# Cross-attention in a decoder layer: context products in two blocks a group, eight exponential buffers, maximum products over all 128 rows

## The chip, the cores and the metric

One NeuronCore of a Trainium2 chip. The time is device microseconds (us) of one launch. Lower is better.

## The reference

One pre-norm decoder layer on 4 sequences of 256 tokens, width 256, all in float32. Three sublayers, each added to its input: self-attention with one head, cross-attention with 16 heads on a context of 1601 positions of width 64, and a mixture of 16 experts, two a token, with a shared expert. The part that matters here is the cross-attention:

```
q_big  = einsum('bshk,hkq->bshq', (layernorm(x) @ Wq.T) split in 16 heads, w_kc_q)
kv     = kv_c * cos + rotate_half(kv_c) * sin                # 1601 x 64 per sequence
q_r    = einsum('bshq,hqr->bhsr', q_big, W_qr)
k_r    = einsum('bld,hdr->bhlr', kv, W_kr)
attn   = softmax(einsum('bhsr,bhlr->bhsl', q_r, k_r))        # 16 heads x 256 x 1601
ctx    = einsum('bhsl,bld->bhsd', attn, kv)                  # 64 numbers a query
out    = (ctx through w_kc_kv and Wo)
```

After it, `h = silu(x Wg) * (x Wu)` and `h Wdown` for the two experts of each token.

## The kernel before, in words

The program has a block of instructions for each engine; the engines run their lists in order and meet only in semaphores. A prologue does the self-attention and folds the query and key weights, so that queries meet the 64 numbers of a context position directly. Then comes the loop that this change is about, then the experts.

**The loop.** The work of the cross-attention is cut into G = 16 groups (4 sequences of 4 units of 4 heads); a group has 1024 queries (columns) and KT = 13 tiles of 128 context positions (the last has 65). TensorE's list is written by two loops, `for g`, `for kt` (L741). At each (g, kt) it issues:

- `scores(g, kt)` (L469): for each half of 512 queries a product with `kcat` (L479) and one with `khs` (L482), both into one PSUM bank. Before a half starts, it waits for the exponential of the same half of the tile before (L476), as there is one bank for each half.
- `context(n)` (L485), the product of exponentials and values (L494), 64 output rows for each half, in rows 0 to 63 and 64 to 127 of one bank. The trace shows each of these float32 products as two instructions for each half, four in all. One at kt 0 (the last tile of the group before), and two at each even kt from 2 on.
- `max_chunk(g + 1, i)` (L514): the maximum over keys is needed ahead of the exponentials, so the scores of the next group's high query parts are computed a first time for their maximum. `CHUNKS` (L338) says how many of the 16 chunks stand at each kt. A chunk is two products of 64 contraction rows and 402 columns: L524 with rows 0 to 63 of `Q1` and `kcat`, L526 with rows 64 to 127. It waits until the chunk two before it has been read (`s_mrd`).
- at kt 2 `add_up` (L533) with the softmax's sums, 64 output rows as well; at kt 12 a transpose of the maxima and the queries of the group after next (L510); in single groups key transposes (kt 5 and 8), the output projection of a finished sequence (kt 7 and 9) and router products.

ScalarE (L1096) takes the two exponentials of each tile (L975) into one of four buffers `probs`, and beside them the context (L1002, kt 0), two steps on the sums (L1009 and L1010, kt 3) and the queries' high parts (L983, kt 12). VectorE (L1545) reduces each chunk (L1359), adds up exponentials of the tiles 0, 1, 5, 9, 12 (L1382, L1385), subtracts the queries' low parts (L1343, kt 12) and forms reciprocals (L1392, kt 4). GpSimd adds the other tiles (L1234, L1238) and combines both sums (L1244), for which `add_up` waits. SyncE's queue holds the loads; the down weights of all 16 experts (`wdn`, 4 MB, L407) are loaded ahead of the loop into columns of `big` that the loop leaves alone, and are read first at L917, behind it.

What L479 streams against holds the keys' high part in one half of the 128 rows and their low part in the other; `Q1` holds the queries' high part in both halves. So L524 and L526 see high parts only, each of its own half of the keys.

Of the kernel before, what the change touches and what calls it, by code (L numbers as in the profile page):

```python
# [58 lines left out]
def build(nc, x, ctxk, rope, wqk, wv, bqk, bv, bout, wout, wq, wkcq, wqr, wkr, wkckv, wo, gate, wsgu, wsdn, wgu, wdn, late_c, blank, consts, out):  # L59
# [4 lines left out]
    with es:  # L64
# [47 lines left out]
        probs = part(8192, 12288, a=4)  # L112
# [1654 lines left out]
```

## Time and profile before

| | us |
|---|---|
| runs, lowest, median, highest of 3 | 819.80, 825.71, 827.92 |
| profiled execution | 828.19 |
| its span, first to last instruction | 826.4 |

The rows below are of the profiled execution. In a timeline the columns are start, length, engine, line, operation, what it writes and reads, and in brackets the idle time before it and what ended it. PE is TensorE's matmuls, PEld its weight loads, DVE VectorE, ACT ScalarE, POOL GpSimd. Matmuls are pipelined, their ends are modelled; the step from start to start is what counts.

### The profile page before, as it was taken

The page shows a single profiled execution, that of the slowest core. Times are in us where ns is not written, and L with a number is a line of the kernel's source. Part 1 is how long each engine was busy: PE and PEld are TensorE (multiplying, and loading weights), DVE is VectorE, ACT ScalarE, POOL GpSimd, SP SyncE. Part 2 cuts the span into 40 slices and gives each one's busy share as a digit, 9 for nine tenths or more (in the row PEclk, how much of TensorE's full clock was granted, in tenths as well). Part 3 has the DMA queues.
Part 4 walks back from the last instruction along what each step waited for, and adds up shares of the span by engine and source line. Part 5 has one row for each costly group of instructions (what it writes and reads, how often), then busy time and mean ns, then how long its engine had stood idle before and what let it go on. Part 6 is the DMA issues. An engine that isn't in the chain of part 4 may idle for free.

```text
span 826.4 us, 10495 instructions
## 1 busy us (share of the span) xinstructions
PE 793.6 (96%) x3586; PEld 437.8 (53%) x3586; DVE 498.6 (60%) x747; ACT 389.4 (47%) x788; POOL 433.2 (52%) x226
## 2 busy tenths in 40 slices
PE   6999899999999999999999999999998999999996
PEld 4778544444444544444554444445443444767774
DVE  4246666767668387766767876676687643522224
ACT  3333245555554356554526655453455454324442
POOL 5100049638575656657566866636385777213431
PEclk9997899999999999999999999999999999999999
DMA  9520062030211022030600000000000005233315
GB/s 297 141 103 1 1 274 103 1 103 1 103 63 61 27 78 103 0 104 1 219 1 27 14 6 2 1 1 1 7 14 7 1 1 216 115 105 108 103 61 176
DMA packets 15589, 56.85 MB, mean 69 GB/s; under 512 B 2609, under 2 KB 9265, under 8 KB 14737
## 3 DMA queue, kind: packets, MB, share of 16 engines
q1 hardware_dynamic: 13280, 50.00, 18.0%
q0 software_dynamic: 2256, 6.18, 2.0%
q8 instruction: 30, 0.49, 0.3%
q14 instruction: 23, 0.18, 0.1%
HBM read 48.88 MB, written 26.12 MB: 91 GB/s over the span
## 4 chain that ended last, share of the span: by engine, by line
PE 90%; DVE 5%; ACT 3%; issue 1%; DMA 1%; SPq 0%; POOL 0%; ACTq 0%; DVEq 0%
PE ps L494 23%; PE ps L479 15%; PE ps L482 11%; PE ps L524 9%; PE ps L894 4%; PE ps L510 4%; PE ps L680 4%; PE ps L917 3%; DVE mxp L1359 2%; PE ps L584 2%; PE ps L538 2%; PE ps L811 1%; ACT big L975 1%; PE ps L656 1%; PE ps L843 1%
## 5 line engine op out<-in xcount | busy, mean ns | idle before, releaser
L975 ACT ACTIVATE big<-ps 128x512 f32<-128x512 f32 (+1 forms) x416 | 225.5, 593 | 232.1 <-PE ps L482 229.0
L1359 DVE TENSOR_REDUCE mxp<-ps 128x1 f32<-128x804 f32 x256 | 246.6, 991 | 127.2 <-PE ps L526 126.6
L1238 POOL TENSOR_TENSOR big<-big 128x1024 f32<-128x1024 f32 x96 | 248.5, 2588 | 70.0 <-ACT big L975 64.5
L494 PE MATMUL ps<-big,kvn 128*64 128x512 f32 (+1 forms) x832 | 203.0, 606 | 0.0
L479 PE MATMUL ps<-arr 128*128 128x512 f32 (+1 forms) x416 | 186.5, 448 | 6.3 <-ACT big L975 6.3
L482 PE MATMUL ps<-arr 128*128 128x512 f32 (+1 forms) x416 | 164.7, 396 | 0.2 <-DMA arr<-mrow 0.2
L1234 POOL TENSOR_TENSOR big<-big 128x1024 f32<-128x1024 f32 x16 | 38.1, 2381 | 209.7 <-ACT big L975 209.7
L479 PEld LDWEIGHTS ps<-arr 128*128 128x128 f32 (+1 forms) x416 | 76.6, 184 | 77.9 <-ACT big L975 39.0
L494 PEld LDWEIGHTS ps<-big,kvn 128*64 128x64 f32 (+1 forms) x832 | 49.8, 136 | 95.4 <-issue 77.4
L524 PEld LDWEIGHTS ps<-arr 64*128 64x128 f32 x256 | 42.0, 187 | 107.9 <-issue 78.1
L524 PE MATMUL ps<-arr 64*128 64x402 f32 x256 | 95.1, 420 | 3.6 <-ACT arr L983 1.8
L526 PE MATMUL ps<-arr 64*128 64x402 f32 x256 | 95.2, 420 | 0.0
L1385 DVE TENSOR_TENSOR big<-big 128x1024 f32<-128x1024 f32 (+1 forms) x47 | 78.6, 1673 | 9.4 <-ACT big L975 9.4
L482 PEld LDWEIGHTS ps<-arr 128*128 128x128 f32 (+1 forms) x416 | 77.2, 186 | 9.3 <-DMA arr<-mrow 0.9
L1299 POOL DMA_INDIRECT placed_y<-big x31 | 30.0, 968 | 58.8 <-ACT big L1148 58.5
L983 ACT ACTIVATE arr<-ps 64x512 fp32r<-64x512 f32 x64 | 37.8, 591 | 27.0 <-PE ps L510 26.5
L1659 DVE COPY big<-ps 128x256 f32<-128x256 f32 x31 | 13.2, 425 | 53.1 <-PE ps L905 53.1
L894 PE MATMUL ps<-wgu_sb,big 128*128 x124 | 41.9, 460 | 0.3 <-ACT big L1136 0.3
L526 PEld LDWEIGHTS ps<-arr 64*128 64x128 f32 x256 | 42.0, 187 | 0.0
L1244 POOL TENSOR_TENSOR big<-big 128x1024 f32<-128x1024 f32 x15 | 35.7, 2378 | 8.2 <-DVE big L1385 8.1
L1343 DVE TENSOR_TENSOR arr<-ps,arr 64x512 fp32r<-64x512 f32 x32 | 22.0, 688 | 28.6 <-ACT arr L983 28.4
L510 PE MATMUL ps<-hT,A_sb 128*128 128x256 f32 x128 | 32.2, 396 | 0.7 <-ACT hT L1038 0.7
(202 smaller groups left out, 838.4 us busy)
## 6 DMA issues: line engine op xcount, KB each, us to landing
sorted_x<-in_blank SPq DMA_DIRECT2D x16, 1032.0 KB, 7.0
wgu_sb<-in_wgu SPq DMA_DIRECT2D x1, 5632.0 KB, 17.4
big<-in_wdn SPq DMA_DIRECT2D x1, 4096.0 KB, 12.4
big<-sorted_x SPq DMA_DIRECT2D x31, 129.0 KB, 2.1
big<-in_wq SPq DMA_DIRECT2D x4, 512.0 KB, 17.3
big<-in_wo SPq DMA_DIRECT2D x4, 512.0 KB, 5.4
big<-placed_y SPq DMA_DIRECT2D x4, 512.0 KB, 5.6
sorted_x<-in_blank SPq DMA_DIRECT2D x1, 1935.0 KB, 13.9
```

Of the source, the lines that this page charges most:

```text
L479: mm(ps[0:m, half, :], kcat[:, b % 2, kt * P:kt * P + m], Q1[:, g % 2, cols], start=True, stop=False)
L482: mm(ps[0:m, half, :], khs[:, b % 2, kt * P:kt * P + m], Q2[:, g % 2, cols], start=False, stop=True).then_inc(s_sc, 1)
L494: last = mm(ps[64 * r:64 * r + 64, 2, :], kvn[0:m, (g // UNITS) % 2, kt, :], probs[0:m, n % 4, r * 512:r * 512 + 512], start=kt == 0, stop ...
L510: last = mm(ps[:, 6, t * S:(t + 1) * S], A_sb[:, k, u * 256 + t * P:u * 256 + (t + 1) * P], hT[:, k, b * S:(b + 1) * S], start=k == 0, sto ...
L524: mm(ps[:, 4 + 2 * (c % 2), 0:CW], Q1[0:64, g % 2, t * P:(t + 1) * P], kcat[0:64, b2, at:at + CW], start=True, stop=True)
L526: mm(ps[:, 5 + 2 * (c % 2), 0:CW], Q1[64:128, g % 2, t * P:(t + 1) * P], kcat[64:128, b2, SPLIT + at:SPLIT + at + CW], start=True, stop=Tr ...
L894: last = mm(ps[:, 4 + t % 2, 0:2 * I], xT[:, t % 3, k * P:(k + 1) * P], wgu_sb[:, bass.ds(experts[t] * (KD * 2 * I) + k * 2 * I, 2 * I)], ...
L975: acts(probs[0:m, n % 4, half * 512:half * 512 + 512], ps[0:m, half, :], ACT.Exp).then_inc(s_exp, 1)
L1234: nc.gpsimd.tensor_tensor(accP, probs[:, (KT * g + ON_POOL[0]) % 4, :], probs[:, n % 4, :], ALU.add).then_inc(s_addP, 1)
L1238: nc.gpsimd.tensor_tensor(accP, accP, probs[:, n % 4, :], ALU.add).then_inc(s_addP, 1)
L1359: V.reduce_max(mxp[:, t, half:half + 1], ps[:, 4 + 2 * half:6 + 2 * half, 0:CW], AX.XY).then_inc(s_mrd, 1)
L1385: V.tensor_tensor(a[0:m], a[0:m], probs[0:m, n % 4, :], ALU.add).then_inc(s_addD, 1)
```

## The change

Three things. First, `context` is issued in two blocks a group: the first 7 tiles at kt 7, and the last 6 at kt 0 of the next group (`CONTEXTS`). The exponentials have eight buffers in place of four; the four new ones take the columns of the last eight experts' down weights. These are loaded (`wdn_rest`) behind the loop. VectorE's additions move to the same places (`ADDS_AT`): tiles 0, 1 and 5 at kt 7, tiles 9 and 12 at kt 0 of the next group, ahead of the chunks there. Second, a maximum chunk is two products over all 128 rows, so of high and low key parts, each 402 columns. Third, the chunks stand elsewhere: two at kt 0, one at each of kt 1 to 6, one ahead of the context block at kt 7 and two behind it, then 1, 2, 2 and none at kt 11 and 12.

```diff
-        probs = part(8192, 12288, a=4)
+        prob_bufs = [big[:, at:at + 1024] for at in (8192, 9216, 10240, 11264, 20992, 22016, 23040, 24064)]
...
+        WDN_EARLY = 20992 - 16896
...
-        CHUNKS = (1, 2, 1, 2, 1, 2, 1, 2, 1, 2, 1, 0, 0)
+        CHUNKS = (2, 1, 1, 1, 1, 1, 1, 2, 1, 2, 2, 0, 0)
+        AHEAD = {7: 1}
+        CONTEXTS = {0: (7, 13), 7: (0, 7)}
+        ADDS_AT = {0: (9, 12), 7: (1, 5)}
...
-                    load("wdn", wdn_sb, wdn)
+                    load("wdn", wdn_sb[:, 0:WDN_EARLY], wdn[:, 0:WDN_EARLY])
...
             load("wgu", wgu_sb[:, :], wgu)
+            sp.wait_ge(s_pv, KT * G)
+            sp.wait_ge(s_addP, ADDS_P * G)
+            sp.wait_ge(s_addD, ADDS_D * G - 1)
+            sp.wait_ge(s_sum, G)
+            load("wdn_rest", wdn_sb[:, WDN_EARLY:], wdn[:, WDN_EARLY:])
...
                 if i == 0:
                     pe.wait_ge(s_qhi, g + 1)
+                    if g < UNITS:
+                        evacuated(pe, ("K", 3))
+                    else:
+                        pe.wait_ge(s_klo, 4 * (g // UNITS))
...
-                mm(ps[:, 4 + 2 * (c % 2), 0:CW], Q1[0:64, g % 2, t * P:(t + 1) * P],
-                   kcat[0:64, b2, at:at + CW], start=True, stop=True)
-                mm(ps[:, 5 + 2 * (c % 2), 0:CW], Q1[64:128, g % 2, t * P:(t + 1) * P],
-                   kcat[64:128, b2, SPLIT + at:SPLIT + at + CW], start=True, stop=True).then_inc(s_mch, 1)
+                for part_of in range(2):
+                    lo = part_of * SPLIT + at
+                    last = mm(ps[:, 4 + 2 * (c % 2) + part_of, 0:CW], Q1[:, g % 2, t * P:(t + 1) * P],
+                              kcat[:, b2, lo:lo + CW], start=True, stop=True)
+                last.then_inc(s_mch, 1)
...
-                    if kt == 0 and g:
-                        context(KT * g - 1)
-                    elif kt and kt % 2 == 0:
-                        context(KT * g + kt - 2)
-                        context(KT * g + kt - 1)
+                    if g + 1 < G:
+                        for i in chunks_ahead(kt):
+                            max_chunk(g + 1, i)
+                    for n in contexts_at(g, kt):
+                        context(n)
...
                 if t == 0:
                     arrived(pe, "wdn")
+                    arrived(pe, "wdn_rest")
...
-                if n >= 4:
-                    act.wait_ge(s_pv, n - 3)
-                    g4, kt4 = divmod(n - 4, KT)
+                if n >= PR:
+                    act.wait_ge(s_pv, n - PR + 1)
+                    g4, kt4 = divmod(n - PR, KT)
...
                     if g + 1 < G:
+                        for i in chunks_ahead(kt):
+                            max_chunk(g + 1, i)
+                    if kt in ADDS_AT and (kt or g):
+                        for at in ADDS_AT[kt]:
+                            add_to_dve(g if kt else g - 1, at)
+                    if (g, kt) == (G - 1, KT - 1):
+                        add_to_dve(g, 9)
+                    if g + 1 < G:
                         for i in chunks_beside(kt):
                             max_chunk(g + 1, i)
-                    if kt in ON_DVE and KT * g + kt < KT * G - 1:
-                        add_to_dve(g, kt)
```

The order of instructions shows two places. TensorE in the middle of a group, before, from kt 6's two context products to the end of kt 7 (L494 are products of the contexts, L524 and L526 the halves of a chunk, L479 and L482 the scores):

```order
L494 MATMUL ps<-big,kvn 64x512 x4
L524 MATMUL ps<-arr 128x402
L526 MATMUL ps<-arr 128x402
L479 MATMUL ps<-arr 128x512
L482 MATMUL ps<-arr 128x512
L479 MATMUL ps<-arr 128x512
L482 MATMUL ps<-arr 128x512
L524 MATMUL ps<-arr 128x402
L526 MATMUL ps<-arr 128x402
L524 MATMUL ps<-arr 128x402
L526 MATMUL ps<-arr 128x402
```

The same engine now, from kt 6's chunk to the two chunks of kt 7 that stand behind the context block (lines of the changed file: L556 a chunk, L505 and L508 the scores, L520 the contexts):

```order
L556 MATMUL ps<-arr 128x402 x2
L505 MATMUL ps<-arr 128x512
L508 MATMUL ps<-arr 128x512
L505 MATMUL ps<-arr 128x512
L508 MATMUL ps<-arr 128x512
L556 MATMUL ps<-arr 128x402 x2
L520 MATMUL ps<-big,kvn 64x512 x14
L556 MATMUL ps<-arr 128x402 x4
```

Seven context products stand together where two stood, and kt 6 has no other work behind its scores than one chunk.

VectorE over the border of two groups, before, from kt 12 to the reciprocals of kt 4 (L1371 the row of maxima, L1343 the low query parts, L1359 reduces a chunk, L1382 and L1385 add exponentials, L1392 begins the reciprocals):

```order
L1371 TENSOR_SCALAR mrow<-ps 8x128
L1385 TENSOR_TENSOR big<-big 65x1024
L1343 TENSOR_TENSOR arr<-ps,arr 64x512 x2
L1359 TENSOR_REDUCE mxp<-ps 128x1 x3
L1382 TENSOR_TENSOR big<-big 128x1024
L1359 TENSOR_REDUCE mxp<-ps 128x1 x3
L1392 TENSOR_TENSOR big<-big,ps 128x512
```

And now (L1403, L1375, L1417, L1391 and L1424 are the same operations in the changed file):

```order
L1403 TENSOR_SCALAR mrow<-ps 8x128
L1375 TENSOR_TENSOR arr<-ps,arr 64x512 x2
L1417 TENSOR_TENSOR big<-big 128x1024
L1417 TENSOR_TENSOR big<-big 65x1024
L1391 TENSOR_REDUCE mxp<-ps 128x1 x5
L1424 TENSOR_TENSOR big<-big,ps 128x512
```

Both late additions of a group now stand between the low query parts and the first chunk's reduction.

## Rows read from the trace of the kernel before

**Rows 1.** The page, busy time of the engines, share of the span, instructions.

```profile
PE 793.6 (96%) x3586; PEld 437.8 (53%) x3586; DVE 498.6 (60%) x747; ACT 389.4 (47%) x788; POOL 433.2 (52%) x226
```

**Rows 2.** The page, chain of work that ended last, by engine.

```profile
PE 90%; DVE 5%; ACT 3%; issue 1%; DMA 1%; SPq 0%; POOL 0%; ACTq 0%; DVEq 0%
```

**Rows 3.** Windows: length, busy PE, PEld, DVE, ACT, POOL, granted clock, DMA.

```profile
207.07:242.08 35.01, 34.70 (x151) 15.99 (x149) 24.13 (x26) 18.08 (x34) 22.15 (x10) 1.00 0.17 61
...
660.12:693.27 33.15, 31.63 (x129) 13.43 (x130) 15.28 (x17) 17.30 (x37) 26.00 (x14) 1.00 0.08 23
```

**Rows 4.** Timeline of TensorE, around a pair of context products.

```profile
299.79 0.39 PE L482 MATMUL ps<-arr 128*128 128x512 f32 x1
300.11 1.94 PE L494 MATMUL ps<-big,kvn 128*64 128x512 f32 x8
301.98 0.44 PE L524 MATMUL ps<-arr 64*128 64x402 f32 x1
...
302.36 0.50 PE L479 MATMUL ps<-arr 128*128 128x512 f32 x1
302.70 0.40 PE L482 MATMUL ps<-arr 128*128 128x512 f32 x1
```

**Rows 5.** Timeline of all engines, a kt with two chunks.

```profile
327.76 0.39 PE L479 MATMUL ps<-arr 128*128 128x512 f32 x1
327.76 0.19 PEld L482 LDWEIGHTS ps<-arr 128*128 128x128 f32 x1
327.99 0.39 PE L482 MATMUL ps<-arr 128*128 128x512 f32 x1
...
328.31 0.45 PE L524 MATMUL ps<-arr 64*128 64x402 f32 x1
...
328.60 0.34 PE L524 MATMUL ps<-arr 64*128 64x402 f32 x1
...
328.88 0.50 PE L479 MATMUL ps<-arr 128*128 128x512 f32 x1
...
329.21 0.39 PE L482 MATMUL ps<-arr 128*128 128x512 f32 x1
```

**Rows 6.** Timeline of all engines, last group, kt 1 and 2.

```profile
663.28 1.08 PE L494 MATMUL ps<-big,kvn 65*64 65x512 f32 x4
...
664.29 0.50 PE L479 MATMUL ps<-arr 128*128 128x512 f32 x1
...
664.62 0.39 PE L482 MATMUL ps<-arr 128*128 128x512 f32 x1
...
665.14 1.09 ACT L975 ACTIVATE big<-ps 128x512 f32<-128x512 f32 x2
...
665.79 0.50 PE L479 MATMUL ps<-arr 128*128 128x512 f32 x1 [0.31 <-ACT big L975]
```

**Rows 7.** Timeline of ScalarE at kt 3 of a group.

```profile
333.96 1.08 ACT L975 ACTIVATE big<-ps 128x512 f32<-128x512 f32 x2 [3.15 <-PE ps L482]
334.93 0.61 ACT L1009 ACTIVATE big<-ps 128x512 f32<-128x512 f32 x1
...
336.11 1.06 ACT L975 ACTIVATE big<-ps 128x512 f32<-128x512 f32 x2
```

**Rows 8.** Timeline of VectorE over a border of groups.

```profile
321.78 2.48 DVE L1385 TENSOR_TENSOR big<-big 65x1024 f32<-65x1024 f32 x1 [0.31 <-ACT big L975]
325.35 1.39 DVE L1343 TENSOR_TENSOR arr<-ps,arr 64x512 fp32r<-64x512 f32 x2 [1.10 <-ACT arr L983]
...
328.80 1.90 DVE L1359 TENSOR_REDUCE mxp<-ps 128x1 f32<-128x804 f32 x2 [0.50 <-PE ps L526]
330.62 1.22 DVE L1382 TENSOR_TENSOR big<-big 128x1024 f32<-128x1024 f32 x1
```

**Rows 9.** The page, DMA issues: KB each, us to landing.

```profile
big<-in_wdn SPq DMA_DIRECT2D x1, 4096.0 KB, 12.4
```

**Rows 10.** Line L917, the experts' down products: length ns, first and last start.

```profile
L917 PE MATMUL ps<-big x124: 379/379/422, 735.1 to 807.3; 128*128 x124
```

More of the change, by code:

```diff
@@ L111, in build, with probs_of @@
         ctxn = part(0, 8192, a=G)
-        probs = part(8192, 12288, a=4)
+        prob_bufs = [big[:, at:at + 1024] for at in (8192, 9216, 10240, 11264, 20992, 22016, 23040, 24064)]
+        PR = len(prob_bufs)
+        def probs_of(n):
+            return prob_bufs[n % PR]
         accD = part(12288, 14336, a=2)
@@ L200, in build @@
         ld_ctx = sem("ld_ctx")
-        for n in ("wdn", "wsgu", "wsdn", "late", "wgu", "blank"):
+        for n in ("wdn", "wdn_rest", "wsgu", "wsdn", "late", "wgu", "blank"):
             loads[n] = sem("ld_" + n)
@@ L337, in scatters @@
             return g > 2 * UNITS and g % UNITS == 1 and kt in SCATTER_AT
-        CHUNKS = (1, 2, 1, 2, 1, 2, 1, 2, 1, 2, 1, 0, 0)
+        CHUNKS = (2, 1, 1, 1, 1, 1, 1, 2, 1, 2, 2, 0, 0)
+        AHEAD = {7: 1}
+        CONTEXTS = {0: (7, 13), 7: (0, 7)}
+        ADDS_AT = {0: (9, 12), 7: (1, 5)}
         KPREP_AT = {(1, 5): 0, (1, 8): 1, (2, 5): 2, (2, 8): 3}
-        assert sum(CHUNKS) == NCHUNK
+        assert sum(CHUNKS) + sum(AHEAD.values()) == NCHUNK
         def projects(g):
@@ L345, in chunks_beside, with chunks_ahead, contexts_at @@
         def chunks_beside(kt):
-            return range(sum(CHUNKS[:kt]), sum(CHUNKS[:kt + 1]))
+            lo = sum(CHUNKS[:kt]) + sum(n for at, n in AHEAD.items() if at <= kt)
+            return range(lo, lo + CHUNKS[kt])
+        def chunks_ahead(kt):
+            lo = chunks_beside(kt).start
+            return range(lo - AHEAD.get(kt, 0), lo)
+        def contexts_at(g, kt):
+            lo, hi = CONTEXTS.get(kt, (0, 0))
+            if (g, kt) == (G - 1, KT - 1):
+                lo, hi = CONTEXTS[0][0], KT - 1
+            base = KT * (g if kt else g - 1)
+            return range(base + lo, base + hi) if base >= 0 else range(0)
         def prepares_keys(g, kt):
@@ L494, in context @@
                     last = mm(ps[64 * r:64 * r + 64, 2, :], kvn[0:m, (g // UNITS) % 2, kt, :],
-                              probs[0:m, n % 4, r * 512:r * 512 + 512], start=kt == 0, stop=kt == KT - 1)
+                              probs_of(n)[0:m, r * 512:r * 512 + 512], start=kt == 0, stop=kt == KT - 1)
                 last.then_inc(s_pv, 1)
@@ L548, in add_up_last @@
                 for r in range(2):
-                    mm(ps[64 * r:64 * r + 64, 3, :], ones64[0:LAST, :], probs[0:LAST, n % 4, r * 512:r * 512 + 512],
+                    mm(ps[64 * r:64 * r + 64, 3, :], ones64[0:LAST, :], probs_of(n)[0:LAST, r * 512:r * 512 + 512],
                        start=False, stop=False)
@@ L974, in exponentials @@
                     act.wait_ge(s_sc, 2 * n + half + 1)
-                    acts(probs[0:m, n % 4, half * 512:half * 512 + 512], ps[0:m, half, :], ACT.Exp).then_inc(s_exp, 1)
+                    acts(probs_of(n)[0:m, half * 512:half * 512 + 512], ps[0:m, half, :], ACT.Exp).then_inc(s_exp, 1)
             def query_high(g):
@@ L1233, in add_to_pool @@
                         pool.wait_ge(s_acc, g)
-                    nc.gpsimd.tensor_tensor(accP, probs[:, (KT * g + ON_POOL[0]) % 4, :], probs[:, n % 4, :],
+                    nc.gpsimd.tensor_tensor(accP, probs_of(KT * g + ON_POOL[0]), probs_of(n),
                                             ALU.add).then_inc(s_addP, 1)
@@ L1237, in add_to_pool @@
                     pool.wait_ge(s_addP, ADDS_P * g + at - 1)
-                    nc.gpsimd.tensor_tensor(accP, accP, probs[:, n % 4, :], ALU.add).then_inc(s_addP, 1)
+                    nc.gpsimd.tensor_tensor(accP, accP, probs_of(n), ALU.add).then_inc(s_addP, 1)
             def combine(g):
@@ L1381, in add_to_dve @@
                         dve.wait_ge(s_sum, g - 1)
-                    V.tensor_tensor(a, probs[:, (KT * g + ON_DVE[0]) % 4, :], probs[:, n % 4, :], ALU.add).then_inc(s_addD, 1)
+                    V.tensor_tensor(a, probs_of(KT * g + ON_DVE[0]), probs_of(n), ALU.add).then_inc(s_addD, 1)
                 else:
                     dve.wait_ge(s_addD, ADDS_D * g + at - 1)
-                    V.tensor_tensor(a[0:m], a[0:m], probs[0:m, n % 4, :], ALU.add).then_inc(s_addD, 1)
+                    V.tensor_tensor(a[0:m], a[0:m], probs_of(n)[0:m], ALU.add).then_inc(s_addD, 1)
             def reciprocal_sum(g):
```

1 line of the change is left out of this document (added).

## The prediction

> **What bounds the kernel now.** I read the busy times first: TensorE is busy for 96% of the span [rows 1]. Then the chain of waits, which runs 90% through TensorE [rows 2]. Then one ordinary group of the loop (no key transposes, no projection): 35.01 us, TensorE busy for 34.70 of them, VectorE for 24, ScalarE for 18, GpSimd for 22, at a granted clock of 1.00 [rows 3]. So in the loop TensorE waits for almost nothing, and a change in it is worth what it takes from TensorE's list, less the waits that it brings. Both are read from start to start in the timelines.
>
> *Steps on TensorE.* A score product follows the one before after 0.23 [rows 5], a tile's four take 0.92. After a product of another tile shape, or after a wait, the first step is 0.34 (302.36 to 302.70 [rows 4]), 0.11 more. Two context products take 1.87 from their start to the next instruction [rows 4], one takes 1.01 [rows 6]: 0.86 for each and 0.15 for the block. Entering costs 0.32 in place of 0.23 [rows 4], and the next full-array product has its 0.11: a block costs 0.09 + 0.15 + 0.11 = 0.35 whatever it holds. A single chunk behind a block costs 0.38 (301.98 to 302.36 [rows 4]). Two chunks among scores cost 0.09 + 0.29 + 0.28 + 0.10 = 0.76 (327.99 to 328.31, 328.60, 328.88, 329.21 [rows 5], the first and last less the plain 0.23).
>
> *The loop through ScalarE.* With only one bank for each half, the next tile's first half waits for this tile's first exponential. In the last group nothing else stands between, and the rows show what that costs: L482 at 664.62, the exponential at 665.14, the next tile's L479 at 665.79 [rows 6]. That is 0.52 + 0.65; with the step from L479 to L482 in front (0.23, or 0.33 after a wait) no tile can follow the one before in less than 1.40, and 1.50 once TensorE has waited. Before, the context products at every even kt and the two chunks at the odd ones hid this everywhere but at kt 12.
>
> **The change part by part.**
>
> *Chunks over 128 rows.* No row shows a full-array product of 402 columns. By its columns it takes 402/512 of 0.23 = 0.18; no weight load, 0.19 [rows 5], is shorter; at worst it takes the whole 0.23. I take 0.19, as the load is the nearer row. Sixteen chunks: 32 x 0.19 = 6.08. Before: six singles at 0.38 and five doubles at 0.76, 6.08. So the sum over chunks is unchanged; the pair ran side by side, but paid for it in shape changes.
>
> Here a page speaks against the change. Rows 5 show L482's weight load beginning at 327.76, in the same moment as the product before it, both on the full array. The Trainium skill, "TensorE: Matmul & The Clock Gate", Part 3, "The mechanism", says that LDWEIGHTS overlaps with in-flight matmuls only when the row group differs; by that the load's 0.11 would come on top of each of the 32 products. By the row it does not.
>
> *Contexts in two blocks.* Seven blocks a group before (kt 12, 0, 2, 4, 6, 8, 10), three now: kt 7, kt 0, and kt 2, where `add_up` loses its company. 4 x 0.35 = 1.40 saved, on the path.
>
> *What comes back as waits.* With one chunk a tile has 0.92 + 0.38 = 1.30 of work, under the 1.40 to 1.50 of the loop. An ordinary group, tile by tile (1.03 is 0.92 after a wait or a shape change):
> kt 0: 0.92 + 0.35 + 6 x 0.86 + 0.76 = 7.19.
> kt 1: 1.40. kt 2: 1.03 + 0.35 + 0.86 + 0.38 = 2.62. kt 3: 1.40.
> kt 4: 1.50, and 0.65 because ScalarE now does the sums' two steps while TensorE has nothing else: they put 1.18 between two exponentials (334.93 to 336.11 [rows 7]); the exponential of kt 4 starts 2.90 after kt 3's scores, TensorE goes on 0.65 later, at 3.55, in place of 2.90. 2.15.
> kt 5 and 6: 3.00. kt 7: 1.03 + 0.38 + 0.35 + 7 x 0.86 + 0.76 = 8.54. kt 8: 1.40. kt 9: 1.03 + 0.76 = 1.79.
> kt 10: 0.92 + 0.76, and a wait for VectorE: a reduction starts 0.49 after its chunk (328.31 to 328.80), the next 0.90 later, and frees its bank after 1.0 [rows 5, 8]; with two chunks at kt 9 and two at kt 10 that is about 2.4 against 1.87 of work, so 0.55 and the 0.11 behind it. 2.34.
> kt 11: 1.40 (no chunk). kt 12: 1.03 + 2.0 for the maxima's transpose and the queries.
> Sum 36.3. The same steps for the group before: 13 x 0.92 + 14 x 0.86 + 6.08 + 7 x 0.35 + 0.41 for the one wait + 2.0 = 34.9, measured 35.01. So an ordinary group grows by about 1.3: 1.4 saved, 2.7 lost.
>
> *The other groups.* Groups 1 to 14 have this shape. In three of them the output projection at kt 7 and 9 gives VectorE its time back (no 0.66): +0.65. In six, key transposes at kt 5 and 8 fill two waits of 0.19: +0.9. Five are ordinary. 5 x 1.3 + 3 x 0.65 + 6 x 0.9 = 13.9. Group 0 passes five context products on (4.3), has five blocks fewer (1.75) and some 2.0 of new waits: -4.0. The last group has no chunks, so nearly every tile takes 1.50: by the steps 36.7, against 31.3 before (33.15 [rows 3] without the 1.87 that belongs to kt 12 of group 14): +5.4. Together 13.9 - 4.0 + 5.4 = 15.3.
>
> *Costed at nothing.* The second half of the down weights: both loads behind the loop, 7.7 MB, take some 23 us at the 12.4 for 4 MB [rows 9]; the loop ends at 693 [rows 3], L917 first reads at 735.1 [rows 10]. Cover 42, so about 19 to spare; if it were gone, each us late is a us. SyncE's next wait, for the experts' table, ends later still. The half load ahead of the loop and the prologue's chunks (VectorE sets their pace, 0.90 each, against 0.38) change nothing. Eight buffers: an exponential waits for a context product and an addition eight tiles back; by the table these are done (contexts 0 to 6 at kt 7, first needed at kt 8). The late additions on VectorE, ahead of the chunks at kt 0: the low query parts end about 4.0 after the query projection (326.74 [rows 8], with two context blocks and one tile's scores between), the first chunk now stands some 6.4 behind it and its reduction 7.1, so there are 3.1. An addition takes 1.22 or 2.48 [rows 8]; GpSimd by then waits for this very sum, so I take 1.22, twice 2.44, which fits. At 2.48 it does not (rival 2). All 1.3 a group is thus net of a gain that is certain and waits that hang on one loop.
>
> The profiled execution took 828.19, of which 826.4 is span; it lies 2.5 above the median of 825.71. 828.2 + 15.3 = 843.5, in terms of the median 841. The steps are rounded to 0.01 and there are some 500 of them in each group; as the plain sum for before came out 0.1 under the measured group and other groups 0.4 above it by odd work that may hide waits, I take 1 off: 840.
>
> **The rivals.**
> 1. *TensorE hardly waits for ScalarE.* For: ScalarE is busy for 18 of 35 us. Against: it is not its load but the way there and back, and rows 6 show it. If the waits came to nothing, 14 x 1.4 saved, group 0 and the last +1: 825.7 - 18.6 = 807.
> 2. *The late additions hold up the chunks.* Place: VectorE at kt 0. Twice 2.48 ends 1.9 after the first chunk's reduction could start, and the third chunk waits for it. It decides from additions of 1.55 on. Price 1.9 + 0.11 a group, 14 groups, 28: 868. For: 2.48 stands in the row beside GpSimd's work. Against: GpSimd's last addition should be over by then.
> 3. *Waits of half the size*, for instance when the weight load behind a wait is hidden (0.11 at some eight places a group) and VectorE keeps up at kt 10 (0.55): 36.3 - 1.4 = 34.9, as before: about 827.
> 4. *Weight loads exposed.* 32 x 0.11 = 3.5 a group, 1.1 of it in waits that stand there anyway: 15 x 2.4 = 36 more, 876. The Trainium skill, in the section named above, would have it so; the row does not.
>
> **How the numbers follow.** About 1%, 8 us, is what a measurement of this kernel can tell from no change. Forecast, with its own range from 0.18 to 0.23 a product (-2 to +8) and a third of the waits either way: 832 to 852, chance 0.47; it lies over 834 in nearly all of it. Rival 1: 0.18. Rival 3: 0.22. Rival 2: 0.10. Rival 4: 0.03. Faster by over 1% is rival 1, 0.18; within 1% rival 3 and the forecast's low edge, 0.24; slower 0.58. The range reaches into rival 1 and towards rival 2, from 810 to 860.
>
> **What would show it.** Right: TensorE's L505 with idle time ended by ScalarE's exponentials at kt 2 to 8, some 100 times 0.1 to 0.7; 1.50 from tile to tile there; chunk products at 0.19; three shape changes a group; groups of 36. Wrong: single-chunk tiles at 1.30, or a group under 34.5. Rival 2 shows as a wait of about 2 at kt 1 on VectorE's reduction, rival 4 as a step of 0.30 inside a chunk.

## The result and the profile after

The changed kernel takes 849.89 us (median of 4, 848.19 to 852.46) against 824.3 (median of 4): ratio 1.0316, 95% interval 1.0252 to 1.0379. It is slower by 25.6, where 14 were forecast. Its profiled execution took 851.58 with a span of 849.8.

The page: busy times, and the chain by engine. TensorE's share of the chain fell from 90% to 77%, and ScalarE, VectorE and a DMA took over what it lost [rows 1, 2].

```profile
PE 796.1 (94%) x3586; PEld 486.9 (57%) x3586; DVE 536.9 (63%) x747; ACT 389.9 (46%) x788; POOL 424.3 (50%) x226
...
PE 77%; DVE 10%; ACT 6%; DMA 3%; issue 3%; SPq 0%; POOL 0%; ACTq 0%; DVEq 0%
```

Two windows, the same ordinary group as in [rows 3] and the last group with all its context products (which reaches further than the window in [rows 3]). The columns are those of [rows 3]. TensorE has 0.36 more work in the ordinary group and 1.0 more idle time; in the last one the granted clock is 0.92.

```profile
674.32:715.84 41.52, 37.23 (x141) 15.39 (x142) 19.67 (x18) 17.22 (x36) 27.70 (x15) 0.92 0.11 39
204.86:241.25 36.39, 35.06 (x150) 19.00 (x150) 26.77 (x26) 18.08 (x34) 21.29 (x9) 1.00 0.17 59
```

The waits of TensorE (us in total, times, longest). The kernel before had 6.3 in 21 times for the exponentials, 1.7 in 4 for the reductions of a chunk, and 0.2 for the row of maxima.

```profile
PE ps L505 <- ACT big L1007: 15.7, 36, 0.9
PE ps L556 <- DVE mxp L1391: 7.9, 19, 1.4
...
PE ps L508 <- DMA arr<-mrow: 4.4, 14, 1.5
```

The timeline of TensorE in that group, kt 4 to 6, where four score products and one chunk stand between two tiles. From 217.30 to 219.43 it is 2.13 (forecast 2.15), from there to 220.92 it is 1.49 (forecast 1.50), though this second wait has no mark of its own.

```profile
217.30 0.50 PE L505 MATMUL ps<-arr 128*128 128x512 f32 x1
...
218.35 0.53 PE L556 MATMUL ps<-arr 128*128 128x402 f32 x2
219.43 0.50 PE L505 MATMUL ps<-arr 128*128 128x512 f32 x1 [0.54 <-ACT big L1007]
...
220.92 0.50 PE L505 MATMUL ps<-arr 128*128 128x512 f32 x1
```

Read in this way from start to start (the first score product of each tile), an ordinary group of the changed kernel is, with the forecast under it:

| kt | 0 | 1 | 2 | 3 | 4 | 5 | 6 | 7 | 8 | 9 | 10 | 11 | 12 | sum |
|---|---|---|---|---|---|---|---|---|---|---|---|---|---|---|
| measured | 7.86 | 1.39 | 2.63 | 1.39 | 2.13 | 1.49 | 1.50 | 8.52 | 1.45 | 1.80 | 2.19 | 1.39 | 2.65 | 36.39 |
| forecast | 7.19 | 1.40 | 2.62 | 1.40 | 2.15 | 1.50 | 1.50 | 8.54 | 1.40 | 1.79 | 2.34 | 1.40 | 3.03 | 36.3 |

Eleven tiles lie within 0.15. Kt 0 is 0.67 too long, kt 12 0.38 too short. The border of the next group shows why, again on TensorE's timeline: the query projection (L536) is at once followed by scores, and L508, which adds the row of maxima, waits for the DMA that brings it. From L505 at 240.42 to L508 it is 0.82 in place of 0.34.

```profile
238.77 0.27 PE L562 MATMUL ps<-ident,mx 128*8 128x128 f32 x1
238.88 1.89 PE L536 MATMUL ps<-hT,A_sb 128*128 128x256 f32 x8
240.42 0.58 PE L505 MATMUL ps<-arr 128*128 128x512 f32 x1
241.24 0.50 PE L508 MATMUL ps<-arr 128*128 128x512 f32 x1 [0.23 <-DMA arr<-mrow]
...
242.13 5.37 PE L520 MATMUL ps<-big,kvn 128*64 128x512 f32 x24
247.43 1.01 PE L556 MATMUL ps<-arr 128*128 128x402 f32 x4
248.28 0.39 PE L505 MATMUL ps<-arr 128*128 128x512 f32 x1
```

VectorE's timeline at the same border: both late additions together take 2.54, and the reduction behind them waits 1.01 for its chunk, so they hold up nothing.

```profile
244.56 2.54 DVE L1417 TENSOR_TENSOR big<-big 128x1024 f32<-128x1024 f32 x2
248.11 1.90 DVE L1391 TENSOR_REDUCE mxp<-ps 128x1 f32<-128x804 f32 x2 [1.01 <-PE ps L556]
```

The last group, TensorE's timeline: the same wait is 1.47 here, and the block of six products behind it takes 6.89 in place of 5.37.

```profile
674.32 0.47 PE L505 MATMUL ps<-arr 128*128 128x512 f32 x1 [0.25 <-ACT big L1007]
676.26 0.50 PE L508 MATMUL ps<-arr 128*128 128x512 f32 x1 [1.47 <-DMA arr<-mrow]
...
677.27 6.89 PE L520 MATMUL ps<-big,kvn 128*64 128x512 f32 x24
```

In windows, the block's stretch has a granted clock of 0.77 (0.55 in its first 3.5, then 1.00), and a second one later in the group 0.52, about the lower of the two levels (1.2 of 2.4 GHz). TensorE had waited 0.91 for ScalarE at 691.37, ahead of that one. The kernel before has 1.00 from 139 to 660.

```profile
677.20:684.10 6.90, 6.90 (x26) 2.00 (x25) 4.05 (x4) 0.77 (x2) 2.88 (x2) 0.77 0.00 0
...
693.90:697.30 3.40, 3.40 (x8) 1.74 (x7) 3.26 (x3) 1.79 (x3) 3.40 (x3) 0.52 0.00 0
```

In groups 5, 9 and 13, kt 10 takes 3.2 to 4.0. VectorE's timeline in group 5: LayerNorm's Newton step (L1502 to L1508, two numbers a row) stands ahead of the reductions, and its first instruction takes 1.78 where the others take 0.16. The chunk at 316.70 waits 1.40 for the reductions behind it, and from 318.0 to 321.5 the granted clock is 0.58.

```profile
313.18 1.78 DVE L1502 TENSOR_TENSOR lnw<-lnw 128x2 f32<-128x2 f32 x1
314.99 0.16 DVE L1503 TENSOR_TENSOR lnw<-lnw 128x2 f32<-128x2 f32 x1
...
315.66 1.89 DVE L1391 TENSOR_REDUCE mxp<-ps 128x1 f32<-128x804 f32 x2
```

Where the time came from, from the starts of each group's first score product in the two profiled executions:

| part | forecast | measured |
|---|---|---|
| groups 1 to 14 without 5, 9, 13 | +10.8 | +13.2 |
| groups 5, 9, 13 | +3.1 | +8.7 |
| group 0 | -4.0 | -2.6 |
| last group and all behind it on TensorE | +5.4 | +10.2 |
| ahead of group 0's scores | 0 | -6.9 |
| sum | +15.3 | +22.5 |

(The spans differ by 23.4; the rest lies behind TensorE's last instruction.) The -6.9 is not the change's. The loop starts at 103.2 in the profile of the kernel before, 96.2 in that of the changed one, and between 95.3 and 99.4 in every experiment, whichever of the two kernels it was made from. In the profile of the kernel before the granted clock is 0.76 from 72.9 to 101.6; experiment 9, whose order is that of the kernel before, has 1.00 from 72 to 95. Without the -6.9 the parts sum to 29.4, more than the 25.6 between the medians: each of the two profiles is a single execution, and group 0 of the changed one has a low stretch of its own (0.64 from 93.2 to 106).

### The profile page after: what moved, and what is told of

It is laid out like the page before. It is cut to its first block, busy times and chain, and to the rows that moved or that the text cites. A ratio compares the mean times of both kernels' runs of the same rounds, so it can differ in the third digit from the quotient of the medians.

```text
span 849.8 us, 10493 instructions
## 1 busy us (share of the span) xinstructions
PE 796.1 (94%) x3586; PEld 486.9 (57%) x3586; DVE 536.9 (63%) x747; ACT 389.9 (46%) x788; POOL 424.3 (50%) x226
## 4 chain that ended last, share of the span: by engine, by line
PE 77%; DVE 10%; ACT 6%; DMA 3%; issue 3%; SPq 0%; POOL 0%; ACTq 0%; DVEq 0%
PE ps L520 20%; PE ps L505 10%; PE ps L556 10%; PE ps L508 9%; DVE mxp L1391 5%; PE ps L925 4%; ACT big L1007 4%; PE ps L711 3%; PE ps L949 3%; DMA arr<-mrow 3%; PE ps L569 2%; PE ps L615 2%; PE ps L842 1%; PE ps L874 1%; ACT big L1041 1%
## 5 line engine op out<-in xcount | busy, mean ns | idle before, releaser
L1391 DVE TENSOR_REDUCE mxp<-ps 128x1 f32<-128x804 f32 x256 | 244.3, 989 | 74.0 <-PE ps L556 72.5
L505 PE MATMUL ps<-arr 128*128 128x512 f32 (+1 forms) x416 | 184.1, 442 | 15.7 <-ACT big L1007 15.7
L520 PE MATMUL ps<-big,kvn 128*64 128x512 f32 (+1 forms) x832 | 187.2, 600 | 0.0
L508 PE MATMUL ps<-arr 128*128 128x512 f32 (+1 forms) x416 | 168.4, 405 | 4.4 <-DMA arr<-mrow 4.4
L556 PE MATMUL ps<-arr 128*128 128x402 f32 x512 | 138.1, 367 | 11.1 <-DVE mxp L1391 7.9
L556 PEld LDWEIGHTS ps<-arr 128*128 128x128 f32 x512 | 88.0, 189 | 72.7 <-issue 30.8
L520 PEld LDWEIGHTS ps<-big,kvn 128*64 128x64 f32 (+1 forms) x832 | 57.2, 138 | 112.4 <-issue 104.4
L505 PEld LDWEIGHTS ps<-arr 128*128 128x128 f32 (+1 forms) x416 | 77.6, 187 | 73.0 <-ACT big L1007 65.3
L1417 DVE TENSOR_TENSOR big<-big 128x1024 f32<-128x1024 f32 (+1 forms) x47 | 90.3, 1922 | 7.1 <-ACT big L1007 3.8
L508 PEld LDWEIGHTS ps<-arr 128*128 128x128 f32 (+1 forms) x416 | 78.3, 188 | 16.0 <-DMA arr<-mrow 10.5
L1276 POOL TENSOR_TENSOR big<-big 128x1024 f32<-128x1024 f32 x15 | 35.8, 2387 | 79.0 <-DVE big L1417 79.0
L1375 DVE TENSOR_TENSOR arr<-ps,arr 64x512 fp32r<-64x512 f32 x32 | 22.0, 688 | 62.1 <-ACT arr L1015 61.8
L1697 DVE COPY big<-ps 128x256 f32<-128x256 f32 x31 | 13.2, 425 | 53.2 <-PE ps L936 53.2
L1414 DVE TENSOR_TENSOR big<-big 128x1024 f32<-128x1024 f32 x16 | 36.8, 2298 | 0.0
L1034 ACT ACTIVATE big<-ps 128x512 f32<-128x512 f32 x16 | 9.6, 600 | 55.7 <-PE ps L520 55.7
L536 PE MATMUL ps<-hT,A_sb 128*128 128x256 f32 x128 | 32.3, 398 | 0.8 <-ACT hT L1070 0.8
```

What stands on the lines that cost most here:

```text
L505: mm(ps[0:m, half, :], kcat[:, b % 2, kt * P:kt * P + m], Q1[:, g % 2, cols], start=True, stop=False)
L508: mm(ps[0:m, half, :], khs[:, b % 2, kt * P:kt * P + m], Q2[:, g % 2, cols], start=False, stop=True).then_inc(s_sc, 1)
L556: last = mm(ps[:, 4 + 2 * (c % 2) + part_of, 0:CW], Q1[:, g % 2, t * P:(t + 1) * P], kcat[:, b2, lo:lo + CW], start=True, stop=True)
L1391: V.reduce_max(mxp[:, t, half:half + 1], ps[:, 4 + 2 * half:6 + 2 * half, 0:CW], AX.XY).then_inc(s_mrd, 1)
L1414: V.tensor_tensor(a, probs_of(KT * g + ON_DVE[0]), probs_of(n), ALU.add).then_inc(s_addD, 1)
L1417: V.tensor_tensor(a[0:m], a[0:m], probs_of(n)[0:m], ALU.add).then_inc(s_addD, 1)
```

## The experiments

The theory was that seven blocks are not mere cost: each is 0.35 of shape changes, but it also hides the way to ScalarE and back. The rivals were the form of the chunks, the late additions on VectorE, and the load. "Group" is an ordinary one (group 3), from start to start.

**1. The chunks alone** (in the kernel before).

```diff
...
-mm(ps[:, 4 + 2 * (c % 2), 0:CW], Q1[0:64, ...], kcat[0:64, ...])
-mm(ps[:, 5 + 2 * (c % 2), 0:CW], Q1[64:128, ...], kcat[64:128, ...])
+for part_of in range(2):
+    lo = part_of * SPLIT + at
+    last = mm(ps[:, 4 + 2 * (c % 2) + part_of, 0:CW], Q1[:, ...], kcat[:, b2, lo:lo + CW])
...
```

> The kernel before with one part of the change: a chunk is two products over all 128 rows; contexts, buffers, places of the chunks as before. Theory (the chunk form is neutral: 32 products of 0.19 against six singles of 0.38 and five doubles of 0.76, both 6.08 us a group): 824 us, within 4. Rival A (giving up the side by side pair costs the time): 835 to 850. Rival B (the pair's shape changes were the loss): 805 to 815. The step inside a chunk is 0.18 to 0.19 in the first case, 0.23 or 0.30 under A.

824.42, ratio 1.000 (0.9963 to 1.0036), group 35.11 against 35.01. TensorE's timeline (a tile's last score product, its chunks, the next tile) has four chunk products in 0.80, where the two pairs before took 0.76 over the plain steps. The form of the chunks makes no difference that the times can tell, and no weight load comes on top.

```profile
209.64 0.39 PE L482 MATMUL ps<-arr 128*128 128x512 f32 x1
209.87 0.96 PE L530 MATMUL ps<-arr 128*128 128x402 f32 x4
210.67 0.39 PE L479 MATMUL ps<-arr 128*128 128x512 f32 x1
```

**2. The block ahead of the border** (in the changed kernel: tiles 7 to 12 at kt 12 of their own group, behind the query projection).

```diff
-CONTEXTS = {0: (7, 13), 7: (0, 7)}
+CONTEXTS = {KT - 1: (7, 13), 7: (0, 7)}
...
```

> The changed kernel, with the block of tiles 7 to 12 issued at kt 12, behind the query projection and ahead of the next group's first scores, in place of behind them. Theory (at kt 0 the second score product waits for the row of maxima, whose DMA had 4 us of context products as cover before and has only the query projection now; 7.86 us at kt 0 against 7.19 by the steps): the wait on the DMA goes, kt 12 and kt 0 together lose 0.6 a group, with the last group's 1.5 some 10 us, to 840. Rival (another wait, on ScalarE's query parts or VectorE's late additions, ends in its place): 848 to 852.

839.0 (838.32 to 842.7), ratio 1.0186 (1.0129 to 1.0244); group 35.92. The waits of TensorE have no line for the row of maxima now; the two others stand as they were. The last group's granted clock is 1.00. So the order at the border of groups, with the wait that the forecast left out, is worth 10.9; groups 1 to 14 together fall by 8.2.

```profile
PE ps L505 <- ACT big L1007: 16.3, 38, 0.9
PE ps L556 <- DVE mxp L1391: 7.9, 19, 1.4
PE ps L623 <- DMA big<-in_wout: 6.9, 1, 6.9
PE ps L562 <- DVE mx L1397: 2.9, 3, 1.5
```

**3 and 4. Shorter exponentials**, in the changed kernel and in the one before: from the ninth tile on (there from the fifth) half the columns of each exponential are left out.

```diff
+w = 512 if n < PR else 256
-acts(probs_of(n)[0:m, half * 512:half * 512 + 512], ps[0:m, half, :], ACT.Exp)
+acts(probs_of(n)[0:m, half * 512:half * 512 + w], ps[0:m, half, 0:w], ACT.Exp)
```

> The changed kernel, where from the ninth tile on each exponential takes 256 of its 512 columns (half of the exponentials are left out). Theory (the way to ScalarE and back sets the pace of tiles with one chunk): an exponential gets some 0.25 shorter, the shortest tile goes from 1.40 to 1.50 down to 1.15 to 1.25, below the 1.30 of work; kt 1, 3 and 8 lose 0.1, kt 4 0.8, kt 5 and 6 0.2 each, kt 11 0.25, the last group ten times 0.25: 24 to 30 us, to 820 to 826. Rival (the waits are TensorE's own, or its clock): 843 or more.

> The kernel before with the same exponentials of 256 columns (half of them left out), as the control. Theory: only kt 12 of each group and the last group's odd tiles wait for ScalarE, 15 x 0.25 and 6 x 0.25: 5 us, to 819. If this one falls as far as the changed kernel, ScalarE's share of the loss is not shown.

The changed kernel fell to 831.62 (ratio 1.0088, 1.0054 to 1.0122), 18 less; kt 1, 3 and 11 went from 1.39 to 1.34, 1.29 and 1.18, kt 4 from 2.13 to 1.70, while kt 8 rose from 1.45 to 1.79. The kernel before stayed where it was, 826.24 (1.0027, 0.9991 to 1.0064). Two numbers missed: the changed kernel did not reach 820 to 826, and the control did not fall to 819: its 6.3 of waits for ScalarE went down to 0.2, but those for VectorE's reductions rose from 5.4 to 12.5. Still, the same edit takes 18 from the one and nothing from the other, and of the 25.6 between them 5.4 are left. Had the control fallen by its 6, the share that hangs on the exponentials would be some 12; so, as an estimate, 12 to 18 of the 25.6. In the list of the changed kernel with the edit, behind one wait for a load ahead of the loop, the first three are:

```profile
PE ps L556 <- DVE mxp L1392: 7.3, 19, 1.2
PE ps L508 <- DMA arr<-mrow: 5.0, 16, 1.7
PE ps L505 <- ACT big L1008: 5.0, 15, 0.6
```

**5. A chunk moved** (from experiment 2).

```diff
-CHUNKS = (2, 1, 1, 1, 1, 1, 1, 2, 1, 2, 2, 0, 0)
+CHUNKS = (2, 1, 2, 1, 1, 1, 1, 2, 1, 2, 1, 0, 0)
```

> The changed kernel with the block of tiles 7 to 12 ahead of the next group's scores (the earlier run of 839.0 us), and now one chunk pair taken from kt 10 and put to kt 2. Theory (at kt 10 two tiles with two chunks each stand in a row, so the chunk waits for VectorE's maxima of the one before; in groups 5, 9 and 13, where VectorE also works on LayerNorm, longer): kt 10 falls from 2.22 to about 1.40 us, kt 2 rises from 2.63 to about 3.0, so 0.4 to 0.6 us less in each ordinary group and 1.5 us less in each of groups 5, 9 and 13: some 10 us less, about 829 us. Rival (VectorE is short of time as a whole, so that the wait only goes to another tile): 836 to 840 us, with the wait of the chunk products for VectorE unchanged at about 8 us.

838.68, ratio 1.017 (1.0111 to 1.0229): a miss. Kt 10 fell to 1.39 and an ordinary group to 35.56, as expected, but group 5 grew by 2.6 and group 13 lost only 0.6. In group 5 the wait went to other tiles: kt 4 takes 3.91 and kt 12 9.72, where experiment 2 has 2.46 and 8.33.

**6. Three blocks** (from experiment 2; the sums' multiplication goes to kt 3 too).

```diff
-CHUNKS = (2, 1, 1, 1, 1, 1, 1, 2, 1, 2, 2, 0, 0)
-AHEAD = {7: 1}
-CONTEXTS = {KT - 1: (7, 13), 7: (0, 7)}
+CHUNKS = (2, 1, 2, 1, 1, 2, 1, 2, 1, 2, 1, 0, 0)
+AHEAD = {}
+CONTEXTS = {KT - 1: (7, 13), 3: (0, 3), 7: (3, 7)}
...
```

> The same order with the first block of context products cut in two: tiles 0 to 2 at kt 3, tiles 3 to 6 at kt 7, tiles 7 to 12 at kt 12; the multiplication of the two sums stands at kt 3 too, and the chunks are moved to suit. Theory (each block costs TensorE about 0.35 us, each tile without a block about 0.2 us of waiting for ScalarE, and the longer a row of tiles without a block, the more of them wait): three blocks whose products give ScalarE time to catch up make 34.4 us a group by the steps of the traces, against 35.9 with two blocks and 35.1 before: about 815 us (812 to 820). Rival (the cost of a block is larger than 0.35 us and the waits are what any order has): 839 us or more, a third block adding its price to the run with two.

854.12, ratio 1.038 (1.0321 to 1.0439): a clear miss, and the size of the rival. But its reason was not the rival's. TensorE waits 28.6 for VectorE's reductions now and 7.1 for the exponentials:

```profile
PE ps L556 <- DVE mxp L1391: 28.6, 31, 2.5
PE ps L505 <- ACT big L1007: 7.1, 25, 0.3
```

VectorE's timeline at kt 7: both additions, 3.05 and 3.22, stand ahead of the reductions at 234.03. A block of seven products (8.5) covered them; this one with its chunks takes 5.6, and kt 8 takes 3.25.

```profile
226.81 1.00 DVE L1391 TENSOR_REDUCE mxp<-ps 128x1 f32<-128x804 f32 x1 [0.22 <-PE ps L556]
227.73 3.05 DVE L1414 TENSOR_TENSOR big<-big 128x1024 f32<-128x1024 f32 x1
230.88 3.22 DVE L1417 TENSOR_TENSOR big<-big 128x1024 f32<-128x1024 f32 x1
234.03 2.79 DVE L1391 TENSOR_REDUCE mxp<-ps 128x1 f32<-128x804 f32 x3
```

**7. Thirteen blocks** (experiment 1 with one context product at every tile).

```diff
-if kt == 0 and g:
-    context(KT * g - 1)
-elif kt and kt % 2 == 0:
-    context(KT * g + kt - 2)
+if kt or g:
     context(KT * g + kt - 1)
```

> The kernel before with its chunks over all 128 rows, and one context product at each of the 13 tiles, instead of six pairs and a single one: 13 blocks a group instead of 7. Theory (a block costs about 0.35 us for the changes from score products to context products and back, whatever is in it): six more blocks are 2.1 us a group, less some 0.5 for the wait at kt 11 that a product now covers: about 1.6 us a group, 847 to 849 us against 824. Rival (what the blocks save is only waiting, and their changes of shape cost next to nothing): 818 to 824 us, as no tile is then without a product to cover its wait.

850.94, ratio 1.0342 (1.0281 to 1.0403); group 37.22 against 35.11 in experiment 1. The 2.1 looks like six times 0.35, but the tiles say otherwise. Each of kt 1 to 4 and 7 to 10, taken in pairs, has one block more, and each pair grows by 0.28 or 0.29. TensorE's timeline has that price: 0.32 into the block where 0.23 is the plain step, 1.01 for a product of 0.86, and 0.84 for four chunk products behind it, which take 0.80 among scores. Kt 5 and 6 grow by 1.21, as a chunk waits 0.63 for VectorE's reductions, which stand behind a step on the sums that takes 2.50 here and 0.81 in experiment 1. Kt 11 and 12 shrink by 0.25: the product at kt 11 hides the wait there, as expected. The time came out above 847 to 849, with TensorE's waits for VectorE's reductions up from 1.4 to 9.7.

```profile
211.97 0.39 PE L482 MATMUL ps<-arr 128*128 128x512 f32 x1
212.29 1.08 PE L494 MATMUL ps<-big,kvn 128*64 128x512 f32 x4
213.30 1.01 PE L530 MATMUL ps<-arr 128*128 128x402 f32 x4
214.14 0.40 PE L479 MATMUL ps<-arr 128*128 128x512 f32 x1
...
226.19 0.64 PE L530 MATMUL ps<-arr 128*128 128x402 f32 x2 [0.63 <-DVE mxp L1361]
```

**8. The additions apart** (from experiment 6).

```diff
-CHUNKS = (2, 1, 2, 1, 1, 2, 1, 2, 1, 2, 1, 0, 0)
-ADDS_AT = {0: (9, 12), 7: (1, 5)}
+CHUNKS = (2, 1, 2, 1, 1, 1, 2, 2, 1, 2, 1, 0, 0)
+ADDS_AT = {0: (9, 12), 3: (1,), 7: (5,)}
```

> The kernel with three blocks of context products (the run of 854.1 us), with VectorE's late additions taken apart: the addition for tile 1 stands at kt 3, beside the block of tiles 0 to 2, that for tile 5 alone at kt 7 (both stood at kt 7), and one chunk pair goes from kt 5 to kt 6. Theory (the run of 854.1 was slow because two additions of 3.1 us each stood ahead of the chunk maxima of kt 7 and only 5.6 us of block covered them, so that the chunks of kt 8 waited 1.85 us a group for VectorE; the price of the third block itself was small): kt 8 falls from 3.25 to about 1.40 us, kt 5 and kt 6 together from 3.95 to about 3.3, an ordinary group from 37.1 to about 34.7, 15 groups some 36 us: 815 to 826 us. Rival (VectorE has no room for the additions ahead of the chunks wherever they stand, and a third block costs more than it saves): 840 to 854 us, with the wait of the chunk products for VectorE still above 20 us in all.

826.21, ratio 1.003 (0.9996 to 1.0065), just above what was expected; group 34.67, kt 8 1.39. TensorE's wait for the reductions fell from 28.6 to 7.8. So experiment 6 was slow mostly by the place of two additions: of the 2.45 that an ordinary group lost, 1.86 are at kt 8, and most of the rest at kt 5 and 6, between which a chunk moved. What kept this one level with the kernel before were groups 5, 9 and 13, at 38.7 to 39.6 against 35.8 to 37.5.

**9. The load alone** (the kernel before with the last eight experts' down weights behind the loop, and the waits ahead of that load).

```diff
-load("wdn", wdn_sb, wdn)
+load("wdn", wdn_sb[:, 0:WDN_EARLY], wdn[:, 0:WDN_EARLY])
...
+load("wdn_rest", wdn_sb[:, WDN_EARLY:], wdn[:, WDN_EARLY:])
```

> The kernel before with one part of the change alone: the down weights of the last eight experts are loaded by a transfer of their own behind the loop, with the waits that the changed kernel has ahead of it. Theory (the transfer has some 19 us to spare before the first down product): 824 us, ratio 1.00, and no wait of TensorE for it. Rival (the transfer delays the reads of the sorted rows or the first down products by up to its own 12 to 14 us): 830 to 838 us.

823.03, ratio 1.0016 (0.9976 to 1.0057). No wait of TensorE for it; it costs nothing, as forecast.

**10. LayerNorm's steps earlier** (from experiment 8), and **11. the same Newton step in the changed kernel.**

```diff
-STATS_AT, AGGR_AT, ESTIMATE_AT, NEWTON_AT, SCALE_AT = 0, 2, 3, 8, (9, 10)
+STATS_AT, AGGR_AT, ESTIMATE_AT, NEWTON_AT, SCALE_AT = 2, 2, 3, 6, (9, 10)
```

(In 11 only the 8 becomes 6.)

> The kernel with three blocks and the additions apart (the run of 826.2 us, groups of 34.7), with VectorE's LayerNorm steps of groups 5, 9 and 13 moved beside the blocks: statistics from kt 0 to kt 2, the Newton step from kt 8 to kt 6. Theory (what the order with few blocks still loses to the kernel before lies in those three groups: 38.7 to 39.6 us against 35.8 to 37.6, from VectorE's steps standing ahead of the chunk maxima of kt 9 and kt 10, and from the clock drops that follow those waits): the three groups fall to about 35.3 us, 12 us in all: some 815 us, ratio 0.985 to 0.993. Rival (the steps only wait in another place, and the blocks at kt 3 and kt 7 grow or their chunks wait): 822 to 828 us, ratio 1.00.

> The changed kernel itself with one edit: the Newton step of groups 5, 9 and 13 moved from kt 8 to kt 6, beside the block of kt 7. Theory (that step held VectorE ahead of the chunk maxima of kt 10, which the forecast of 840 us left out): kt 10 of those groups falls from 3.6 to 4.0 us to about 2.2, and kt 12 of group 5 from 3.78 to 2.65, where a clock drop followed the wait: 5 to 7 us in all, 843 to 845 us. Rival (the wait has another cause, the three additions of a pair of chunks alone): kt 10 stays at 3.6 or more and the time at 849 to 851.

832.66, ratio 1.0135 (1.0096 to 1.0174), slower than experiment 8; and 848.57, ratio 1.0298 (1.025 to 1.0347), no change that the times can tell. Both miss. In 11, kt 10 of groups 5 and 13 fell to 2.26 and 2.09, but kt 8 rose to 3.72 and 2.60. In 10, kt 8 of the two is 4.73 and 7.21, and VectorE's timeline of group 5 has the Newton step at 4.8 in all:

```profile
295.15 1.86 DVE L1502 TENSOR_TENSOR lnw<-lnw 128x2 f32<-128x2 f32 x1
297.04 0.16 DVE L1503 TENSOR_TENSOR lnw<-lnw 128x2 f32<-128x2 f32 x1
297.24 2.30 DVE L1504 TENSOR_SCALAR lnw<-lnw 128x2 f32<-128x2 f32 x1
299.57 0.16 DVE L1505 TENSOR_TENSOR lnw<-lnw 128x2 f32<-128x2 f32 x1
```

GpSimd's timeline has its two additions there, 294.62 to 299.51: L1502 begins behind the start of the first and ends with it, L1504 with the second.

```profile
294.62 4.89 POOL L1270 TENSOR_TENSOR big<-big 128x1024 f32<-128x1024 f32 x2
```

So the step's own work (five instructions of 0.16) is not what costs; it should not stand between VectorE's reductions while GpSimd adds.

**12. The Newton step beside the block of kt 12** (from experiment 8; ScalarE scales both halves behind it).

```diff
-STATS_AT, AGGR_AT, ESTIMATE_AT, NEWTON_AT, SCALE_AT = 0, 2, 3, 8, (9, 10)
+STATS_AT, AGGR_AT, ESTIMATE_AT, NEWTON_AT, SCALE_AT = 2, 2, 3, KT - 1, KT - 1
...
```

> The kernel of 826.2 us (three blocks, additions apart) with the LayerNorm steps of groups 5, 9 and 13 where the chunk maxima are not behind them: statistics at kt 2, the Newton step at kt 12 beside the block of 8.2 us, when GpSimd's additions for tiles 10 and 11 are nearly over, and ScalarE's scaling behind it. Theory (the Newton step's instructions on two numbers a row take 1.8 to 2.3 us instead of 0.16 while GpSimd adds, and the maxima of the chunks queue behind them; what three blocks gain elsewhere is hidden by these three groups): they fall from 38.7 to 39.6 us to about 35, 12 us in all: some 814 us, ratio 0.985 (0.980 to 0.993). Rival (the step's cost has only moved once more, to the row of maxima or the low half of the query at kt 12, or the groups' clock drops have another cause): 822 to 830 us, with kt 12 or kt 0 of these groups longer.

814.32 (811.28 to 817.32), ratio 0.9892 (0.9833 to 0.9952): about 1% faster than the kernel before, and each run below each of its runs (819.49 to 831.37). Groups 5, 9 and 13 take 35.1, 35.5 and 35.2, an ordinary one 34.67, and the granted clock is 0.997 over the span. Against the kernel before, groups 1 to 14 are 9.0 shorter: 5.3 in the eleven groups without the step, 3.7 in groups 5, 9 and 13. The step was not moved in the kernel before, so how much of the 3.7 it could have had too is not shown. The first waits of TensorE: that for the reductions of a chunk, 7.8 in experiment 8, is down to 1.0 and not among them.

```profile
PE ps L623 <- DMA big<-in_wout: 6.9, 1, 6.9
PE ps L505 <- ACT big L1007: 6.9, 24, 0.3
PE ps L562 <- DVE mx L1398: 3.1, 3, 1.5
```

VectorE's timeline of group 5: one of the small instructions still takes 2.22, but TensorE does not wait for what is behind it.

```profile
306.72 0.28 DVE L1404 TENSOR_SCALAR mrow<-ps 8x128 fp32r<-8x128 f32 x1 [0.60 <-PE ps L562]
...
307.10 2.22 DVE L1504 TENSOR_TENSOR lnw<-lnw 128x2 f32<-128x2 f32 x1
```

## Why the prediction was right in its direction and too small

- *The range.* The measured 849.9 lies in 832 to 852, partly by luck: the range allowed for chunk products of up to 0.23 and for longer waits for ScalarE, and neither came. What filled it were terms that the sum had too small or did not have.
- *Steps on TensorE: right but for the block.* A chunk product follows another after 0.185 (forecast 0.19), and the chunks' new form is neutral (experiment 1). A block costs 0.28 to 0.29 net where four chunk products stand behind it (experiment 7), not 0.35; in the changed kernel kt 2 and 7, with their blocks, still came within 0.02 of the sum. By the rule that the prediction took from the Trainium skill ("TensorE: Matmul & The Clock Gate", Part 3, "The mechanism") the loads between chunks on the full array would have been exposed; at 0.185 for 402 columns against 0.23 for 512 the trace does not agree, and rival 4 falls. The same section of the Trainium skill excepts a load into the background weight buffer, which may run ahead; a load that begins together with the product before it (327.76 in [rows 5]) does not speak against that.
- *Waits for ScalarE: right.* The tiles at 1.39 to 1.50, and 2.13 at kt 4, are as worked out, and experiment 3 shows that they hang on the exponential's length. The profile marks only 36 of these waits, not some 100: a wait of 0.1 shows in the tile's start, not in the list. Rivals 1 and 3 fall.
- *Kt 0 of each group: mis-sized, by a wait left out.* The working put 7.19 there, with no wait. It is 7.6 to 7.9, since the row of maxima's way over the DMA lost the cover of two context products when they left kt 12; that wait is the step which the prediction left out. In the ordinary group 0.5 at kt 12 and kt 10 that did not come balance it, so that the sum of 36.3 looks better than its terms.
- *Groups 5, 9 and 13: mis-sized.* They were costed at +0.9, +0.9 and +1.3 like groups of their kind, and grew by 4.3, 2.9 and 1.5. VectorE's list was counted for the additions and reductions alone; the Newton step was not on it. It is not all of it. In group 5 kt 12 takes 3.78 in place of 2.65, at the low clock behind the wait. In group 9 kt 8, ahead of that step, takes 2.47: a chunk waits for reductions behind VectorE's two additions of kt 7, which take 3.15 and 3.20.
- *The other eleven groups: +10.8 forecast, +13.2 measured.* The ordinary four came as forecast (5.2 in all); those with key transposes took 1.5 more than forecast, those with the projection 0.9. No run tells why.
- *The last group: mis-sized.* +5.4 forecast, +10.2 measured: 1.47 for the row of maxima and two stretches of lower clock, some 1.5 each. Experiment 2 takes wait and low clock away here, and the wait at each border.
- *Group 0: -4.0 forecast, -2.6 measured.* The low clock at its start explains this: where the clock is 1.00 there, group 0 takes 31.18 in experiment 11 (the changed order) and 35.67 in experiment 1 (the order before), 4.5 apart.
- *Rival 2, the late additions.* At kt 1 no wait shows, so it was rightly set aside for the place that was named. The two additions at kt 0 take 1.21 and 1.22 in groups 1 to 14, as chosen; the page's mean of 1.92 for L1417 mixes them with that of kt 7, 3.19. Experiment 6 shows the same mechanism at kt 7, where the additions are slow, as soon as a shorter block stands there.
- *Costed at nothing: right for the load* (experiment 9). The eight buffers were not tried apart, nor the places of the chunks and the additions in the kernel before.
- *The 1 taken off for rounding.* It was reasoned from some 500 steps a group; [rows 3] has 151 products. Nothing else hangs on it.

One step of the account stays open: of the 10.9 that experiment 2 gives back, how much is the wait itself (4.4 in all by the list) and how much the clock and the score products held up behind it.

## What to carry to other kernels

Fewer, longer blocks save a fixed price per block, but a block is also what hides another engine's way there and back: list, for each tile that loses its block, what its own work is and how long that loop takes, and how many long steps of the other engines the block was covering. Then go over every engine's list for that stretch, the odd steps of single groups and each DMA at a border included: here those made most of the difference between the 14 forecast and the 25.6 measured. Three blocks placed where the other engines' long steps stand, with the Newton step moved beside one of them, gained 1.1%; two placed for the count alone lost 3.2%.

## What the hardware showed that was not expected

VectorE's instructions on two numbers a row take 0.16, but 1.78 to 2.30 when GpSimd's addition (2.4) has just begun: they end when it does. The Trainium skill, "SBUF — State Buffer", "SBUF: two separate sides", says that the port pair which the two engines share is an exclusive lock, held for the whole instruction of the one that starts first, where VectorE's instruction has two inputs in SBUF or runs in a mode of two ports; the trace agrees for these instructions, and L1503, at the border of GpSimd's two additions, takes 0.16. And some waits of TensorE of 0.9 to 1.5 were followed by some 3.4 at a granted clock of 0.52 to 0.58, so that they cost two to three times their length: the two of the last group above, that of group 5 at 316.70, and one in experiment 8, below. Not every wait was: in the kernel before TensorE waits 1.92 at 623.62, and the granted clock from 618 to 627 is 1.00. What tells these cases apart stays open. In this window row of experiment 8 the wait of 1.42 lies just ahead:

```profile
308.10:311.50 3.40, 3.39 (x8) 1.89 (x9) 2.08 (x5) 2.37 (x5) 2.74 (x2) 0.52 0.00 0
```
